# V products of an ending head ahead of the round's logits in a fused attention and experts kernel

## What was changed

In every round the loop on TensorE works out where a new head begins. The old head's V products, if the new head begins inside the round, are now issued ahead of the next three halves' logits instead of behind them; the experts and the new head's V products follow the logits as they did.

```diff
@@ -1179,6 +1179,10 @@
                 pe.wait_ge(o_cleared, 1)
                 for c, (ys, hs) in enumerate(plan):
                     halves = range(BUFFERS * c, min(BUFFERS * (c + 1), HALVES))
+                    new_head = [q for q in halves if q % PER_HEAD == 0 and q > halves[0]]
+                    cut = new_head[0] if new_head else halves[0]
+                    for q in range(halves[0], cut):
+                        values(q)
                     for q in range(BUFFERS * (c + 1), min(BUFFERS * (c + 2), HALVES)):
                         logits(q)
                     if c == 1:
@@ -1187,10 +1191,6 @@
                         b1_turn()
                     if c == 6:
                         ranks()
-                    new_head = [q for q in halves if q % PER_HEAD == 0 and q > halves[0]]
-                    cut = new_head[0] if new_head else halves[0]
-                    for q in range(halves[0], cut):
-                        values(q)
                     experts(ys, hs, taken[c])
                     for q in range(cut, halves[-1] + 1):
                         values(q)
```

## What the kernel has to compute

```python
qk = (x @ Wqk).reshape(b, n, H, dh).transpose(0, 2, 1, 3)
v = (x @ Wv).reshape(b, n, H, dh).transpose(0, 2, 1, 3)
dot = jnp.einsum('bhnd,bhmd->bhnm', qk, qk)
q2 = jnp.sum(qk * qk, axis=-1)
logits = (2.0 * dot - q2[..., :, None] - q2[..., None, :]) / math.sqrt(dh)
logits = logits * tau
attn = jax.nn.softmax(logits, axis=-1)
out = jnp.einsum('bhnm,bhmd->bhnd', attn, v)
...
h = jax.nn.relu(jnp.einsum('bsd,edf->besf', x, W1) + b1[:, None, :])
y = jnp.einsum('besf,efd->besd', h, W2) + b2[:, None, :]
out = jnp.einsum('bse,besd->bsd', gates, y)
```

## Baseline

| | |
|---|---|
| median of 3 runs | 1302.79 us (1302.66 to 1305.76) |
| profiled execution, its own time | 1301.76 us |
| its span | 1300.0 us |
| busy: TensorE matmuls, ScalarE, VectorE | 1257.6, 1053.1, 473.4 us |
| granted TensorE clock, mean | 0.997 |
| L1097 matmuls, idle ahead of them | 341.0 us busy, 9.2 us idle, 7.4 of it on ScalarE's L960 |
| L1114 matmuls, idle ahead of them | 34.3 us busy, 2.6 us idle, 1.5 of it on VectorE's L815 |
| L960 exponentials, idle ahead of them | 971.0 us busy, 118.6 us idle, 118.4 of it on L1097 |

### Its profile

The page is one execution under the profiler, slowest core; times in us unless marked ns, Lnnn a source line. Parts: engine busy times, 40 slices in busy tenths (PEclk is TensorE's granted clock), DMA queues, the critical chain, the costliest instruction groups (busy, mean ns, idle before and its releaser), DMA issues. The chain is left out here.

```text
span 1300.0 us, 42589 instructions
## 1 busy us (share of the span) xinstructions
PE 1257.6 (97%) x18291; PEld 719.9 (55%) x18291; DVE 473.4 (36%) x1237; ACT 1053.1 (81%) x1198; POOL 221.8 (17%) x310
## 2 busy tenths in 40 slices
PE   6989999999999999999999999999999999999978
PEld 4544335555555555555555555555555555556866
DVE  5974003222222222323223222222222222326977
ACT  5779998889888888888888888888888888882221
POOL 3211721101001111111111111101101111103860
PEclk9999999999999999999999999999999999999999
DMA  6689584564564575556557445655564575734333
GB/s 186 205 261 231 148 253 82 162 144 114 145 160 107 138 180 121 121 132 187 121 128 182 124 127 126 170 132 123 152 146 109 135 185 121 197 132 131 110 93 130
DMA packets 161331, 193.44 MB, mean 149 GB/s; under 512 B 64024, under 2 KB 128536, under 8 KB 157688
## 3 DMA queue, kind: packets, MB, share of 16 engines
q1 hardware_dynamic: 152104, 173.03, 50.1%
q0 software_dynamic: 9040, 17.71, 4.9%
HBM read 154.63 MB, written 35.95 MB: 147 GB/s over the span
## 5 line engine op out<-in xcount | busy, mean ns | idle before, releaser
L960 ACT ACTIVATE shared<-ps 128x1024 f32<-128x1024 f32 x1024 | 971.0, 1037 | 118.6 <-PE ps L1097 118.4
L1120 PE MATMUL ps<-shared,work 128*17 128x256 f32 x7680 | 478.0, 380 | 0.0
L1097 PE MATMUL ps<-mov,stat 52*128 52x512 f32 x2048 | 341.0, 431 | 9.2 <-ACT shared L960 7.4
L983 DVE TENSOR_TENSOR work<-ps,work 128x256 f32<-128x256 f32 x268 | 113.8, 425 | 572.2 <-PE ps L1142 569.2
L1120 PEld LDWEIGHTS ps<-shared,work 128*17 128x17 f32 x7680 | 218.9, 98 | 150.5 <-issue 27.9
L1097 PEld LDWEIGHTS ps<-mov,stat 52*128 52x128 f32 x2048 | 166.7, 184 | 188.1 <-issue 123.6
L1133 PE MATMUL ps<-XNW,work 128*32 128x256 f32 x2496 | 197.8, 390 | 0.0
L1142 PE MATMUL ps<-work,XNW 128*32 128x128 f32 x4992 | 192.6, 273 | 0.0
L1142 PEld LDWEIGHTS ps<-work,XNW 128*32 128x32 f32 x4992 | 148.9, 110 | 52.8 <-issue 0.2
L799 POOL DMA_DIRECT2D y_slots<-work x39 | 22.1, 568 | 584.2 <-DVE work L989 563.0
L1133 PEld LDWEIGHTS ps<-XNW,work 128*32 128x32 f32 x2496 | 51.7, 108 | 107.5 <-issue 100.5
(11 more groups left out here) (168 smaller groups left out, 659.8 us busy)
## 6 DMA issues: line engine op xcount, KB each, us to landing
XNW<-in_L_ffn_W_dram SPq DMA_DIRECT2D x78, 1024.0 KB, 6.2
stat<-q_parts SPq DMA_DIRECT2D x192, 128.0 KB
mov<-q_parts SPq DMA_DIRECT2D x192, 64.0 KB
q_parts<-XNW SPq DMA_DIRECT2D x16, 512.0 KB, 5.1
xg<-in_L_attn_x_dram SPq DMA_DIRECT2D x12, 512.0 KB, 4.1
x_slots<-work SPq DMA_DIRECT2D x1, 4992.0 KB, 17.9
early<-x_slots SPq DMA_DIRECT2D x156, 32.0 KB, 2.3
early<-in_L_ffn_b_dram SPq DMA_DIRECT2D x39, 128.0 KB, 8.0
```

What stands on the lines that cost most here:

```text
L960: nc.scalar.activation(probs[:, q % DEEP], ps[:, at:at + 2].rearrange("p a b -> p (a b)"), ACT.Exp, scale=head_scale).then_inc(probs_ready, 1)
L983: ins = nc.vector.tensor_tensor(ysb[:, slot], ps[:, EX, 0:D], ysb[:, slot], ALU.add)
L1097: last = nc.tensor.matmul(ps[:, at + r], stat[rows, head % 2, m * P:(m + 1) * P], mov[rows, head % 2, half * 512:(half + 1) * 512], start= ...
L1120: last = nc.tensor.matmul(ps[32 * j:32 * j + VW, AV, half * 256:(half + 1) * 256], Vh[:, head % 2, m], probs[:, q % DEEP, j * 256:(j + 1) ...
```

## Expected

Both engines were taken as near their limit, with ScalarE's exponentials deciding at head ends. Ten two-product ends cost +8.7 us and one-product ends gave back 2, about +6.7 us: 1309.5 us expected, range 1304.5 to 1312.5.

## Timing with the edit

Change in run time: +0.67%.

The changed kernel takes 1312.69 us (median of 10 runs, 1310.3 to 1314.5) where the kernel before took 1302.73 (10 runs beside it). The ratio is 1.0067, 95% interval 1.0054 to 1.008: slower by some 9 us. The profiled execution took 1312.18 us, its span is 1310.5.

What follows compares the result with a forecast made beforehand.

Steps and rivals of the forecast that it cites:

- ScalarE sets the pace at these ends: Head ends with two old V products: six exponentials run unbroken for 5.61 us, so a late start delays the next third logits equally.
- 0.87 us a time, ten times: Ten two-product head ends with experts: logits and exponentials start about 0.87 us later, never given back, +8.7 us.
- ends with one product gain little, though the transpose's wait goes: Nine one-product ends with experts: transpose comes early, exponentials start 0.44 us later, gain 0.44 or 0.07 us each.
- how often each form comes: One-product head ends, two forms gaining 0.44 and 0.07 us: estimated 1 to 3 us in all, entered as 2.
- the small form: One-product head end where the new head's pair began 2.52 us after the round's logits: gain 0.07 us.
- the large: One-product head end where the pair began 2.89 us after the logits, after 0.50 us on VectorE's transpose: gain 0.44 us.
- The strongest way to a faster kernel: ScalarE's idle in ordinary rounds absorbs the late start, transposes' waits go: 1298 us; faster by over 0.3% had 4%.

## Looking back

### Why the prediction was right on the cause and a little low on the time

The main cause: at the ten head ends among the experts where two of the old head's V products stand in the round, the next logits start 0.87 us later, and with them the exponentials. ScalarE's idle time ahead of them was 0.34 us before and 1.20 us after, its next six exponentials ran without a gap (5.61 us in both), and each of these ends became 0.87 us longer: 8.7 of the 10.4 us between the two traces at the last round with experts.

- **Right: ScalarE sets the pace at these ends.** The prediction held that the third logits of the next round wait for the third exponential, so that a late start of the exponentials passes on whole. With the old products behind two of the three halves' logits, ahead of the third, ScalarE started as before and the kernel took 1303.53 us, ratio 1.0001 to before. With the exponentials cut to 640 of 1024 columns the old order took 1299.51 us and the new one 1299.93: the loss was gone, as each of the ten ends cost 0.15 us in place of 0.87, and the ends with one product gained more than they did with full exponentials. With only the ends of two products moved it was all there, 1313.92 us.
- **Right: 0.87 us a time, ten times.** It was read as the distance that the two moved products, 16 matmuls, put between their neighbours. The steps between the traces are 0.86 to 0.88.
- **Right: ends with one product gain little, though the transpose's wait goes.** Nine such ends lie among the experts. The prediction had seen one with a wait of 0.50 us for VectorE's transpose and one without, let the exponentials start 0.44 us later in both, and was left with a gain of 0.44 and of 0.07 us. The steps were 0.45 once and 0.07 to 0.10 eight times.
- **Wrong in size: how often each form comes.** The prediction took 2 us for these nine ends together. It had the two prices and not their counts; the eight ends of the small form and one of the large make 1.1 us. In the trace of before only one end among the experts had the long wait for the transpose (0.50 us), which one look at the waits' count would have said: 1.5 us in two waits, one of them ahead of the experts.
- **Missed: the first 34 rounds.** Their two head ends were given no price. With the products moved at these two alone the kernel took 1305.28 us against 1303.91, 1.4 us more by the medians and 1.7 by the ratio of 1.0013. There no experts stand between the logits, and at the first end ScalarE, which had run without a gap, stopped 0.65 us for logits; that end costs 0.75 us in the trace, and the second gives 0.78 back, as a wait of 1.0 us for the transpose goes. So in that trace the order comes to nothing. In two of the four traces with the new order at the first end it costs 2.4 us there and not 0.75, with the granted clock at its lower level behind it. That such executions make up the 1.4 us is likely and not shown: of the 11 runs with these two ends moved alone three have a mean granted clock of 0.992 and take 1306.5 to 1306.8 us, and none of the 15 runs of before beside them is below 0.993.
- **Why 1309.5 was low.** 8.7 - 1.1 + 1.4 is 9.0 us, where the forecast had 8.7 - 2 = 6.7. The ratio 1.0067 is 8.7 us, the difference of the medians 10.0; the median of 1312.69 stands 0.2 us above the range of 1304.5 to 1312.5, the ratio of the runs gives 1311.5, inside it. The direction was clear: slower by over 0.3% had 80%.
- **The other side.** The strongest way to a faster kernel, that ScalarE's 0.34 us of idle time in an ordinary round would absorb the delay, did not come: 0.87 is more than 0.34, and the idle time lies ahead of the first exponential, where the delay itself arrives, so none of it was to spare behind it. TensorE, not ScalarE, ends that idle time in an ordinary round of 3.19 us.

On the exponentials' own length the traces have 1.04 us in the mean for 1024 columns and 0.705 in the median for 640. The Trainium skill, ScalarE: Activation LUTs, What ACT_TABLE_LOAD costs, gives 186 ns and 0.833 ns per column for an activation with immediate scale and bias, with neighbours overlapping by some 93 ns. An estimate from that page is 1.04 us for 1024 columns and 0.72 for 640, and the traces agree, though the scale comes from a register here. The overlap is larger here: six exponentials take 5.61 us, so each starts 0.91 behind the one ahead of it, and they overlap by some 120 ns.

### What to carry to other kernels

Where two engines are both near their limit, an operation moved ahead on one costs by what it delays on the other. Look for the stretch in which the second engine runs without a gap, and ask when that stretch would start; an idle time that another engine ends ahead of it is no slack for work put in that place. Moved products can stand ahead of part of the other engine's food if enough of it comes first: here two halves' logits ahead of the products kept ScalarE fed, and the order was then free of cost, and of gain (ratio 1.0001, 0.9991 to 1.001).

### What the runs showed of the hardware that was not expected

The granted clock of TensorE is not the same in executions of the same rounds. In the trace of after it fell to 0.50 of 2.4 GHz, its lower level of 1.2, between 130 and 133 us, right behind the first head end, where TensorE had waited for ScalarE three times (0.65, 0.42 and 0.42 us):

```profile
120.00:130.00 10.00, 7.86 (x88) 3.50 (x86) 5.96 (x15) 9.35 (x11) 5.19 (x6) 0.99 0.75 164
130.00:133.00 3.00, 3.00 (x18) 0.77 (x22) 0.00 (x0) 2.50 (x3) 2.39 (x3) 0.50 0.99 237
133.00:136.00 3.00, 3.00 (x42) 1.26 (x34) 0.00 (x0) 1.76 (x2) 2.29 (x3) 0.96 0.54 177
```

These are stretches by window: its length, each engine's busy time (TensorE matmuls, its weight loads, VectorE, ScalarE, GpSimd), and then the granted clock, the DMA share and GB/s. The first product of the new head took 1.91 us there and 1.05 in the trace of the kernel with the change in the first rounds alone, where the clock stayed 1.00 behind the same three waits. The kernel with two-product ends alone had the fall too (0.66 and 0.78 in the same two windows). The one with short exponentials in the new order had not, and no trace with the old order in these rounds had it, nor had the one with two halves' logits first. Two of four traces with the new order there, and none of the four others: that its waits invite the fall may be, and is not shown. It differs from trace to trace where no product is moved as well: between 92 and 102 us, ahead of every moved product, it was at the lower level in all eight traces, in four of them for twice as long as in the others. The Trainium skill, TensorE: Matmul & The Clock Gate, Part 1, says that the number of slow matmuls at the start varies between runs of the same kernel. No kernel was traced twice here, but the mean granted clock of the changed kernel's runs goes from 0.992 to 0.997, which agrees that the clock varies between runs.

TensorE also stops now and then inside a run of matmuls. The eight traces have sixteen such stops of 0.60 to 1.44 us each in rounds without a changed order. Two places recur: out of round 56 six traces are longer than the shortest, by 0.31 to 1.44 us, and out of round 291 five are, by 0.96 to 1.23. Beside each stop stands a transfer of the queue that the page calls "q8 instruction" (143 packets, 2.34 MB, so 16 KB each): in all sixteen TensorE goes on 1.3 to 1.8 us after one of them has landed. At round 56 the packet landed 0.89 us behind the round's first product of L1133 in the trace with the longest stop, and 0.49 us ahead of it in the trace of before, which has none; at round 291 it landed 1.9 to 2.1 us behind that product in the five traces that stop and at most 0.5 behind it in the three that do not. So late instructions are the likely cause; no run here moves these transfers to show it. A difference of 1 us between two single traces of this kernel can be one such stop; the steps by round tell it apart.
